# Denominators and weighted values moved behind the scores in TensorE's order of a fused attention and mixture-of-experts block

## What was changed

In each step of TensorE's program, the denominators and the weighted values of tile s-1 stand right behind the scores of tile s; before, they stood behind the projections of tile s+1 and the second norm's transpose of tile s-2. No instruction is added or removed, and the waits inside each function are as they were.

```diff
             def step(s, k):
                 if exists(k):
                     scores(s, k)
+                if exists(k - 1):
+                    denominators(s - 1, k - 1)
+                    weighted_values(s - 1, k - 1)
                 if exists(k + 1):
                     projections(s + 1, k + 1)
                 if k == -1:
                     pe.wait_ge(consts_in[1], 16)
                     keep_warm(4, ps_u)
                 if exists(k - 2):
                     second_norm_transposed(s - 2, k - 2)
-                if exists(k - 1):
-                    denominators(s - 1, k - 1)
-                    weighted_values(s - 1, k - 1)
                 if k in (0, 1):
                     keep_warm(10 - 4 * k, ps_u)
                 if exists(k - 2):
                     gate(s - 2, k - 2, 0)
                     up(s - 2, k - 2, 0)
```

## The computation

```
x   = x + tanh(g_xattn) * attention(layernorm(x), ctx)        # 32 sequences of 64 rows, 128 features
x   = x + tanh(g_ffn)   * experts(layernorm(x))

attention: q = ln(x) Wq', k = ctx Wk', v = ctx Wv'            # 16 heads of 8
           softmax(q k' / sqrt(8)) v, joined, times Wo'
experts:   logits = x Wr + bias; the top 2 of 8 experts, softmax over the two
           h = silu(x Wg_e) * (x Wu_e); sum over e of weight_e * (h Wd_e)    # 64 features each
           + (silu(x Sg) * (x Su)) Sd                                        # shared, 128 features
```

## Baseline

| what | before |
|---|---|
| median of 3 runs | 149.39 us (149.15 to 149.69) |
| the profiled execution, its own time | 149.23 us |
| its span in the profile | 147.4 us |
| TensorE matmul busy | 135.8 us (92%) |
| VectorE busy | 120.9 us (82%) |
| ScalarE / GpSimd busy | 86.1 us (58%) / 97.7 us (66%) |
| chain that ended last, by engine | DVE 56%, ACT 14%, issue 13%, POOL 5%, PE 5%, DMA 4% |
| granted TensorE clock | 1.0 of full speed |

### One profiled run, no edit

One profiled execution on the slowest core, in us unless ns is written; L12 is line 12 of the kernel. 1 busy time (PEld: TensorE's weight loads), 2 busy tenths in 40 slices (PEclk: granted clock), 3 DMA queues, 4 the chain that ended last, 5 costly groups with the idle time before them and its releaser, 6 DMA issues.

```text
span 147.4 us, 5066 instructions
## 1 busy us (share of the span) xinstructions
PE 135.8 (92%) x1800; PEld 115.4 (78%) x1800; DVE 120.9 (82%) x338; ACT 86.1 (58%) x262; POOL 97.7 (66%) x235
## 2 busy tenths in 40 slices
PE   7949899899999999999999999999999999997953
PEld 7939587589797978797888887888888886875733
DVE  4135578999999999999999999999999989977520
ACT  2317494949393929394857565765758493733510
POOL 1063846397778686868687787868596966467670
PEclk9999999999999999999999999999999999999999
DMA  4981011010201010010101010101000000000000
GB/s 114 310 350 40 7 33 39 1 42 2 60 0 49 9 46 8 18 36 18 36 16 37 0 53 0 53 0 53 0 18 0 18 0 22 0 24 0 18 18 18
DMA packets 5483, 5.77 MB, mean 39 GB/s; under 512 B 608, under 2 KB 4832, under 8 KB 5472
## 3 DMA queue, kind: packets, MB, share of 16 engines
q1 hardware_dynamic: 4896, 4.31, 9.9%
q10 hardware_dynamic: 576, 1.31, 2.6%
HBM read 4.57 MB, written 1.05 MB: 38 GB/s over the span
## 4 chain that ended last, share of the span: by engine, by line
DVE 56%; ACT 14%; issue 13%; POOL 5%; PE 5%; DMA 4%; DVEq 1%; ACTq 0%; POOLq 0%
DVE row_max L473 12%; DVE probs L480 11%; DVE rden L487 7%; ACT probs L307 5%; DVE sg L541 5%; DMA x_all<-x 4%; DVE hu L550 3%; DVE x_all L497 3%; ACT pT L311 2%; DVE x_all L555 2%; ACT hT L327 2%; DVE st L462 2%; DVE x2ln L514 2%; DVE x2l L519 2%; ACT th L319 2%
## 5 line engine op out<-in xcount | busy, mean ns | idle before, releaser
L307 ACT ACTIVATE probs<-probs,rstd 128x512 f32<-128x512 f32 x32 | 22.8, 717 | 16.8 <-DVE probs L480 16.8
L473 DVE TENSOR_REDUCE row_max<-ps_s 128x16 f32<-128x1024 f32 x16 | 19.5, 1216 | 5.4 <-PE ps_s L626 5.4
L228 POOL TENSOR_TENSOR hw<-hu,rw 128x384 f32<-128x384 f32 (+1 forms) x32 | 22.5, 724 | 1.3
L396 POOL TENSOR_TENSOR rstd<-ve,pows 128x1 f32<-128x1 f32 (+1 forms) x32 | 17.9, 558 | 5.4 <-POOL ve L392 3.1
L708 PE MATMUL ps_o<-we,hT 128*128 128x128 f32 x160 | 20.5, 275 | 0.2 <-ACT hT L327 0.2
L634 PE MATMUL ps_s<-cb,probs 128*128 128x128 f32 x128 | 20.0, 279 | 0.6
L480 DVE TENSOR_TENSOR probs<-ps_s,row_max 128x512 f32<-128x512 f32 x32 | 20.4, 680 | 0.1
L708 PEld LDWEIGHTS ps_o<-we,hT 128*128 128x128 f32 x160 | 19.2, 191 | 0.4 <-issue 0.4
L311 ACT COPY pT<-ps_s 128x512 f32<-128x512 f32 x32 | 19.2, 603 | 0.3 <-PE ps_s L634 0.2
L402 POOL TENSOR_TENSOR km<-kT,ca 128x512 f32<-128x512 f32 x16 | 16.7, 1042 | 2.6 <-ACT kT L284 2.6
L315 ACT CAST x2h<-ps_g 128x128 fp32r<-128x128 f32 x16 | 4.3, 266 | 24.1 <-PE ps_g L671 24.1
(11 more groups left out here) (70 smaller groups left out, 318.9 us busy)
## 6 DMA issues: line engine op xcount, KB each, us to landing
ctx<-ctx_x SPq DMA_DIRECT2D x14, 128.0 KB, 2.2
out<-x_all SPq DMA_DIRECT2D x16, 64.0 KB, 1.6
x_all<-x ACTq DMA_DIRECT2D x1, 768.0 KB, 9.6
we<-w_ffn SPq DMA_DIRECT2D x1, 576.0 KB, 9.5
we<-w_ffn SPq DMA_DIRECT2D x1, 388.0 KB, 6.5
ca<-consts_a SPq DMA_DIRECT2D x1, 258.0 KB, 3.4
ctx<-ctx_x ACTq DMA_DIRECT2D x2, 128.0 KB, 5.1
x_all<-x ACTq DMA_DIRECT2D x1, 256.0 KB, 5.6
```

What stands on the lines that cost most here:

```text
L228: eng.tensor_tensor(hw[:, part[f]].rearrange("p (e f) -> p e f", f=FE), hu[:, part[f]].rearrange("p (e f) -> p e f", f=FE), rw[:, e0:e1].r ...
L307: act.activation(half, half, ACT.Exp, scale=rstd1[:, bass.ds(t, 1)]).then_inc(probs_ready[c], 1)
L396: pool.tensor_tensor(rstd, ve, pows[:, 0:1], ALU.pow).then_inc(rstd_ready, 1)
L473: dve.tensor_reduce(row_max[:].rearrange("p (q h) -> p q h", h=4), ps_s[:, :, 0:4 * SEQ].rearrange("p q (h k) -> p q h k", k=SEQ), AX.X, A ...
```

## Forecast, written ahead of the run

VectorE was taken to bound the steady steps. Steps 4 to 14 at 1.49 us (16.4), step 15 0.8, steps 2 and 3 0.9 each, step 16 1.1: together 20.1 us, to 169.5 us, range 165.5 to 172.5.

## Measured

Run time went up by 12.3%.

The changed kernel took 167.73 us (median of 4 runs, 167.26 to 168.01), the kernel before 149.29 us (4 runs, 149.15 to 149.69): a ratio of 1.123, with a 95% interval of 1.119 to 1.126. It is 18.4 us slower. The profiled execution after took 168.01 us, its span is 166.2 us against 147.4, so the two traces differ by 18.8 us.

A forecast was written before the change was run, and what follows sets the result against it.

The forecast's parts named there:

- The block in front of the transpose, in full on each step: TensorE's 1.02 us block delays transpose and x2l; x2l 1.49 us late on each of steps 4 to 14, 16.4 us together.
- The wait brought forward: Denominators on TensorE wait for the same step's second residual, ending at 76.10; block starts about 76.17, projections 77.19 instead of 75.70.
- That VectorE's order passes the delay on: Score shifts, reciprocal and the rest stand behind x2l on VectorE, so its 1.49 us delay falls in full on each step.
- The first and last steps: Steps 2 and 3, without the wait, about 0.9 us each; step 15, without projections, about 0.8; step 16 about 1.1.
- the way to the other side: VectorE's queue swallows the late x2l, only the reciprocal's end wait goes: about 148.8 us; faster by over 0.3%: chance 0.02.
- That the clock stays at its full level: TensorE's clock should stay full; if new gaps took it down, the time would be longer; no size given.

## Looking back

### Why the prediction was right

The prediction was 169.5 us, with a range of 165.5 to 172.5; the kernel took 167.73 us, 18.4 more than before, where 20.1 more were forecast. By the trace 0.8 us of the excess are in the steady steps, 0.7 in the first and last ones, and 0.3 are a gain left out of the sum.

**The main cause.** The second norm's transpose goes out 1.4 us later in every steady step, behind a block of denominators and weighted values (1.02 us) and behind the block's wait for VectorE's second residual (0.39 us from that residual's start). Everything on the way to the next step hangs on it: ScalarE's copy, the low part of the transposed norm (x2l) on VectorE, the score shifts behind that, and TensorE's gate. VectorE stands idle in front of x2l for 18.5 us in all, where it was 1.0 us before. With the transpose put in front of the block and of the projections, and the block still ahead of the projections, the kernel took 152.3 us, so 15.4 of the 18.4 us came back. Of the last 3.0 us (2.6 between the traces) most goes, by the trace, to the projections, which come late there as well: ScalarE copies the keys before it takes the exponential of the scores, and that exponential started about 0.16 us later, counted from x2l, in each steady step.

**The block in front of the transpose, in full on each step: right.** Before, it ran while ScalarE and VectorE turned the transpose into operands for the gate, and so cost nothing there. The forecast put x2l's start 1.49 us late, counted from the second residual; it was 1.40 us late, and a step, 7.72 us before (mean of six steady steps), grew by 1.42 to 9.14 us. The terms measured in the trace after: block 1.02 as forecast, projections 0.66 for 0.67, copy 0.42 as forecast. x2l came 0.30 us behind the copy's start, not 0.35, because the 0.35 read before held a moment in which VectorE was still at the row maximum. With the block left in front of the transpose and the projections moved behind it, the kernel took 158.7 us and a step 0.72 us less than with the change: the projections ahead of the transpose had been paid for at about their own length, 0.66 us.

**The wait brought forward: right.** The forecast had the block wait for the second residual of its own step; it does, and starts 0.39 us behind that residual's start. With the second residual put in front of the second norm on VectorE, so that it ends 0.26 us earlier in a step, the changed kernel took 164.7 us, 3.0 less. In this program the wait exists because the denominators and the down product, which the residual reads, share one PSUM bank at different columns. The Trainium skill, "PSUM — Partial Sum Buffer", section "PSUM bank collisions raise a hardware error", says that two engines must be kept apart by bank and quadrant, whichever columns they touch. No run here takes the order away; what the runs show is its price.

The Trainium skill, "PSUM — Partial Sum Buffer", section "Engine vs sequencer instructions", says that "MATMULs start and complete in program order". The trace of the changed kernel agrees: the projections, whose inputs were ready (ScalarE's value copies had ended at 83.46 us), stood behind the denominators, blocked until 84.36 us, and started at 85.38.

**That VectorE's order passes the delay on: right, but only half of it.** The forecast named the shifts and all else behind x2l in VectorE's order. With x2l moved behind the two shifts, VectorE's wait for it was gone from the steady steps, yet the kernel still took 162.9 us and a step 8.62 us. In that run a second circle, through both engines, was 8.62 us long, against the step of 7.72 us before: from the block over projections, transpose, x2l and gate (2.75 us), over the second gate product, ScalarE's tanh and VectorE's gated products to the second residual (5.54 and 5.40 us in turn), and to the next block (0.40). The forecast had only the way through VectorE's order. Two paths were too long, and mending the nearer one won 0.52 of 1.42 us a step.

**The first and last steps: sized too high, and one term missing.** For steps 2 and 3 0.9 us each was forecast; they cost 0.70 and 0.42. In step 3 the projections had waited 0.35 us for ScalarE's value copies before; that wait is gone with the block in front of them. Step 15 cost 0.66 for 0.8, step 16 1.24 for 1.1. Behind step 16 0.28 us came back, which the sum left out: the reciprocal had waited 0.46 us for the weighted values there, and no longer does. That is the gain which the forecast gave as the way to the other side; it is real, and there is one such place.

**That the clock stays at its full level: missed at the very end of one execution.** In the last stretch of the profiled one the granted clock was 0.72, and the last ten down matmuls took 1.77 us for 1.35: 0.42 us. The other three executions had a mean clock of 1.0 and took 167.26 to 167.78 us, so the 18.4 us between the medians do not rest on this.

### What to carry to other kernels

Independent work in an in-order queue is worth most behind the instruction that starts a round trip through other engines, here transpose, copy, x2l and gate: before moving such a block, ask what it hides behind, and whether its own waits hold up everything queued behind it. Its price here was its full length per step, and could be read from the trace as the chain of starts from the last fixed event to the first late instruction. Where a change lengthens two circles (here to 9.14 us a step through VectorE's order, and to 8.62 through TensorE's gate and back, from 7.72), reordering the engine that shows the idle time brings back only the difference to the other circle.

### What the runs showed of the hardware

In the profiled execution after, TensorE's granted clock fell at the end. The stretches of its trace (us, busy us and number of instructions by engine, then the clock, the DMA share and GB/s):

```profile
159.00:160.80 1.80, 0.38 (x4) 0.18 (x2) 0.38 (x2) 0.00 (x0) 1.57 (x5) 1.00 0.08 23
160.80:162.00 1.20, 0.98 (x5) 0.51 (x5) 0.00 (x0) 0.56 (x2) 0.58 (x2) 1.00 0.07 20
162.00:163.90 1.90, 1.77 (x10) 1.50 (x10) 0.03 (x1) 0.28 (x1) 0.00 (x0) 0.72 0.00 0
163.90:166.20 2.30, 0.00 (x0) 0.00 (x0) 0.33 (x1) 0.00 (x0) 0.00 (x0) 0.50 0.10 29
```

The stretches of the same work in the kernel before:

```profile
141.00:142.40 1.40, 0.03 (x1) 0.00 (x0) 0.35 (x1) 0.00 (x0) 1.17 (x3) 1.00 0.06 18
142.40:143.60 1.20, 0.98 (x5) 0.51 (x5) 0.00 (x0) 0.51 (x2) 0.62 (x2) 1.00 0.12 33
143.60:145.10 1.50, 1.35 (x10) 1.19 (x10) 0.00 (x0) 0.32 (x1) 0.00 (x0) 1.00 0.00 0
```

At 1.00 the clock is at 2.4 GHz, at 0.50 at 1.2 GHz; 0.72 is a stretch with some of each. In both kernels TensorE stood idle for over a microsecond and then ran five transposes in the 1.2 us ahead of those ten matmuls, and only in one execution did the clock fall. The mean clock of whole executions was between 0.976 and 1.0 for the same kernel (the one with the transpose in front: 151.76 us at 1.0, 153.51 us at 0.976; the kernel before: 149.13 us at 1.0, 150.05 us at 0.984). Each execution that was 0.7 us or more above the shortest of its kernel had a mean clock of 0.99 or less; at 1.0 the executions of one kernel lay within about 0.5 us of each other. So a difference of 1 to 2 us between two kernels needs the clock beside it. What decides when it falls stays open.
